# Sparse expert stage of a two-layer decoder: order of the gathered tiles, 128-row bias operands, work behind the last tile

## The edit

- The bias product's operands get 128 rows (the added ones are zero) in place of 40.
- `rank` and `inverse` come directly behind `top2`; the eight shared steps that stood between and around them follow.
- The transposes of a pair of tiles stand two tiles earlier in the list: those of pair q + 1 ahead of `rup` of tile 2q. GpSimd still gathers tile i + 8 after the scatter of tile i.
- The shared expert's last eight `down` steps and the four `gT`/`bias` pairs move from between the tiles to behind the last one.
- The bias rows are loaded and split on GpSimd in the stage before; the inverse permutation is one number per slot (its sign tells first or second choice) in place of two; the read-back has four buffers in place of two.

```diff
-        for x in shared[:FT]:
+        put("rank", h=1)
+        put("inverse", h=1)
+        for x in shared[:2 * FT]:
             put(*x)
-        put("rank", h=1)
-        for x in shared[FT:2 * FT]:
-            put(*x)
-        put("inverse", h=1)
...
         extra = [(x, 0) for x in shared]
+        put("gathered", 0, h=1)
         for i in range(TILES + LAG):
-            if i % 2 == 0 and i < TILES:
-                put("gathered", i // 2, h=1)
+            if i % 2 == 0 and i + 2 < TILES:
+                put("gathered", i // 2 + 1, h=1)
             if i < TILES:
                 put("rup", i)
             if i >= LAG:
                 put("rdown", i - LAG)
-            if i % 4 == 2 and side:
-                put(*side[0][0], h=side[0][1])
-                side = side[1:]
-            elif i > LAG and extra:
-                put(*extra[0][0])
-                extra = extra[1:]
         for x, h in side + extra:
             put(*x, h=h)
         for b in range(B):
             put("final", b)
...
-        of_expert = sb("of_expert", [BROWS + E - 1, TILES], F16)
-        b1r = sb("b1r", [BROWS + E - 1, F], F16)
+        of_expert = sb("of_expert", [P, TILES], F16)
+        b1r = sb("b1r", [P, F], F16)
...
-            load_back(0)
-            load_back(1)
+            for b in range(B):
+                load_back(b)
             for b in range(B):
                 sp.wait_ge(sem("final_summed"), b + 1)
-                if b + 2 < B:
-                    load_back(b + 2)
                 sp.dma_start(tokens(a["out"], b), x[:, b * QT:(b + 1) * QT, :]).then_inc(sem("stored"), 16)
...
                 if kind == "rdown":
                     i, = args
                     pool.wait_ge(sem("mx_read"), routed_down(i))
+                    if not i:
+                        pool.wait_ge(sem("targets_known"), 1)
                     eng.indirect_dma_start(routed[:, :], bass.IndirectOffsetOnAxis(ap=target[:, i:i + 1], axis=0),
                                            ry[:, i % NY, :], None).then_inc(sem(f"routed_stored{i % NY}"), 16)
...
                     for k in range(PAIRS):
                         if k % NT == 0:
                             pe.wait_ge(sem("placed"), k // NT + 1)
-                        last = mm(o[:, 0:2 * TILES], slots16[:, k, :], tiles16[:, k].rearrange("p v i -> p (v i)"),
-                                  start=k == 0, stop=k == PAIRS - 1)
+                        last = mm(o[:, 0:TILES], slots16[:, k, :], tiles16[:, k, :], start=k == 0, stop=k == PAIRS - 1)
...
-                        mm(out, b1r[:, tile(ft)], of_expert[:, i:i + 1].to_broadcast([BROWS + E - 1, P]), start=True, stop=False)
+                        mm(out, b1r[:, tile(ft)], of_expert[:, i:i + 1].to_broadcast([P, P]), start=True, stop=False)
```

More of the change, by code:

```diff
@@ L60 @@
 CONSTS = ([("ident", P), ("cos", S), ("sin", S), ("headmask", J), ("tri", P), ("pick", E),
-           ("tok", NT), ("spare", TILES), ("tileno", TILES), ("expert", 1)]
+           ("spare", TILES), ("tileno", TILES), ("expert", 1)]
           + [(f"or{k}", 3) for k in BITS])
 CONSTS16 = [("id16", P), ("selkh", P), ("selkl", P), ("irep", J * C), ("selm0", J * C), ("selm1", H1 * C),
-            ("slotno", P), ("tileno", TILES), ("tok", NT)]
+            ("slotno", P), ("tileno", TILES), ("tok", PAIRS)]
 def offsets(cols):
@@ L620, in build @@
         at16 = PAIRS * P // 2
-        tiles16 = words[:, at16:at16 + PAIRS * TILES].bitcast(F16).rearrange("p (k v i) -> p k v i", k=PAIRS, v=2)
+        tiles16 = words[:, at16:at16 + PAIRS * TILES // 2].bitcast(F16).rearrange("p (k i) -> p k i", k=PAIRS)
         rhid = words[:, 0:NR * S].rearrange("p (n s) -> p n s", n=NR)
@@ L630, in build @@
         ry = cf[:].rearrange("p (n d) -> p n d", n=NY)
-        back = wf[:, 0:2 * 2 * QT * D].rearrange("p (n k t d) -> p n k t d", n=2, k=2, t=QT)
-        b1f = ou[:].rearrange("p a s -> p (a s)")[:, 0:F]
+        back = [part.rearrange("p (k t d) -> p k t d", k=2, t=QT) for part in
+                (wf[:, 0:2 * S], wf[:, 2 * S:4 * S], on_words[:, 4 * S:6 * S], on_words[:, 6 * S:8 * S])]
         words_w = (ks[:].rearrange("p n s -> p (n s)"), qs[:].rearrange("p n s -> p (n s)"))
@@ L899, in _ @@
                         .then_inc(sem(f"tokens_stored{b}"), 16)
[L900 to L904, removed]
                 if key == ("inverse",):
@@ L923, in load_back @@
                     rows = routed[(k + 1) * NT * P + b * S:(k + 1) * NT * P + (b + 1) * S]
-                    sp.dma_start(back[:, b % 2, k], rows.rearrange("(t p) d -> p t d", p=P))\
-                        .then_inc(sem(f"back_loaded{b % 2}{k}"), 16)
-            load_back(0)
-            load_back(1)
+                    sp.dma_start(back[b][:, k], rows.rearrange("(t p) d -> p t d", p=P))\
+                        .then_inc(sem(f"back_loaded{b}{k}"), 16)
+            for b in range(B):
+                load_back(b)
             for b in range(B):
                 sp.wait_ge(sem("final_summed"), b + 1)
-                if b + 2 < B:
-                    load_back(b + 2)
                 sp.dma_start(tokens(a["out"], b), x[:, b * QT:(b + 1) * QT, :]).then_inc(sem("stored"), 16)
@@ L960, in prepare @@
                     pool.wait_ge(sem("mx_filled"), at[("down", FFN0, E, B - 1, QT - 1)]["mx"] + 1)
+                if not e:
+                    for half in (0, 32):
+                        eng.dma_start(w1f[half:half + E, :], a["b1r"]).then_inc(sem("b1_loaded"), 16)
+                    pool.wait_ge(sem("b1_loaded"), 32)
+                    high = w2f[:].bitcast(F16)[:, 0:F]
+                    eng.tensor_copy(b1r[0:E, :], w1f[0:E, :]).then_inc(sem("bias_split"), 1)
+                    eng.tensor_copy(high[32:32 + E, :], w1f[32:32 + E, :]).then_inc(sem("bias_split"), 1)
+                    pool.wait_ge(sem("bias_split"), 2)
+                    eng.tensor_tensor(b1r[32:32 + E, :], w1f[32:32 + E, :], high[32:32 + E, :], ALU.subtract)\
+                       .then_inc(sem("bias_split"), 1)
+                    pool.wait_ge(sem("bias_split"), 3)
                 eng.dma_start(w1f[:], a["w1"][1, e + 1]).then_inc(sem("expert_loaded"), 16)
@@ L1016, in _ @@
                         eng.memset(b1r[:], 0.0).then_inc(sem("b1_cleared"), 1)
+                        pool.wait_ge(sem("b1_cleared"), 1)
                         eng.memset(gT[:], 0.0).then_inc(sem("gT_set"), 1)
@@ L1551, in _ @@
                     helper_read(pe, helper_of["gathered", i // 2])
-                    once("bias_split", 2)
+                    once("bias_split", 3)
                     once("experts_known", 1)
@@ L1864, in _ @@
                     link(eng.scalar_tensor_tensor(slot_in[:], slot_tile[:], -float(P), slots, ALU.mult, ALU.add))
[L1865 to L1878, removed]
+                    rows = P
                     by_tile = words[0:rows, at16 + PAIRS * TILES:at16 + PAIRS * TILES + E * TILES]\
@@ L1887, in _ @@
                     dve.sem_inc(sem("experts_known"), 1)
+                    for k in range(2):
+                        part_k = slice(k * NT, (k + 1) * NT)
+                        eng.tensor_tensor(slots16[:, part_k, :], c16("slotno").unsqueeze(1).to_broadcast([P, NT, P]),
+                                          slot_in[:, part_k].unsqueeze(2).to_broadcast([P, NT, P]), ALU.is_equal)
+                        link(eng.tensor_tensor(tiles16[:, part_k, :], c16("tileno").unsqueeze(1).to_broadcast([P, NT, TILES]),
+                                               slot_tile[:, part_k].unsqueeze(2).to_broadcast([P, NT, TILES]), ALU.is_equal))
+                        eng.tensor_tensor(tiles16[:, part_k, :], tiles16[:, part_k, :],
+                                          c16("tok")[:, part_k].unsqueeze(2).to_broadcast([P, NT, TILES]), ALU.mult)\
+                           .then_inc(sem("placed"), 1)
@@ L1888, in _ @@
                 elif kind == "inverse":
                     helper_filled(dve, hb)
-                    tok, kind_of = o[:, 0:TILES], o[:, TILES:2 * TILES]
-                    link(eng.tensor_copy(source[:], tok), False)
+                    place = o[:, 0:TILES]
                     spare = lg[:].rearrange("p t e -> p (t e)")
-                    link(eng.scalar_tensor_tensor(spare[:, 0:TILES], kind_of, 0.0, cst("spare"), ALU.is_equal, ALU.mult), False)
-                    eng.tensor_copy(spare[:, TILES:2 * TILES], tok)
@@ L1895, in _ @@
-                    link(eng.tensor_scalar(expert_of[:], kind_of, float(NT * P), None, ALU.mult))
-                    link(eng.tensor_tensor(expert_of[:], expert_of[:], spare[:, TILES:2 * TILES], ALU.add))
-                    eng.tensor_tensor(target[:], expert_of[:], spare[:, 0:TILES], ALU.add).then_inc(read_sem(hb), 1)
-                    helper_read(dve, hb)
-                    dve.sem_inc(sem("slots_known"), 1)
-                    dve.wait_ge(sem("b1_loaded"), 32)
-                    dve.wait_ge(sem("b1_cleared"), 1)
@@ L1903, in _ @@
```

(21 more changed lines are left out.)

## The program it belongs to

```python
def _mlp(x, w1, b1, w2, b2):
    h = jax.nn.gelu(jnp.einsum('bsd,di->bsi', x, w1) + b1)
    return jnp.einsum('bsi,id->bsd', h, w2) + b2
router_probs = jax.nn.softmax(jnp.einsum('bsd,de->bse', x, gate_w) + gate_b, axis=-1)
expert_values, expert_indices = jax.lax.top_k(router_probs, k=TOP_K)
expert_values = expert_values / (jnp.sum(expert_values, axis=-1, keepdims=True) + 1e-09)
h = jax.nn.gelu(jnp.einsum('bsd,edi->bsei', x, ew1) + eb1)
all_outputs = jnp.einsum('bsei,eid->bsed', h, ew2) + eb2
...
moe_out = jnp.einsum('bse,bsed->bsd', weights_E, all_outputs)
return x + _mlp(x, sh_w1, sh_b1, sh_w2, sh_b2) + moe_out
```

## Baseline

| what | value |
| --- | --- |
| time, median of 3 runs | 1222.3 us (1216.99 to 1236.61) |
| profiled execution: its time, its span | 1223.82 us, 1222.0 us |
| busy in the span: PE, DVE, ACT, POOL | 83%, 64%, 58%, 29% |
| first and last bias product of a gathered tile | 1055.3 and 1195.4 us |
| 1020 to 1040 us: PE busy, granted clock | 8.82 us, 0.70 |
| 1040 to 1060 us: PE busy, granted clock | 6.55 us, 0.50 |
| 1060 to 1080 us: PE busy, granted clock | 17.10 us, 0.60 |
| 1120 to 1140 us: PE busy, granted clock, DMA share | 16.73 us, 1.00, 0.66 |
| routing on DVE, steps `top2` to the tiles' experts known | about 1024 to 1043 us |
| first gather issued, first transposes | 1049.31 and 1053.64 us |

### One profiled run, no edit

One profiled execution on the slowest core, in us unless ns is written; L12 is line 12 of the kernel. 1 busy time (PEld: TensorE's weight loads), 2 busy tenths in 40 slices (PEclk: granted clock), 3 DMA queues, 4 the chain that ended last, 5 costly groups with the idle time before them and its releaser, 6 DMA issues.

```text
span 1222.0 us, 23967 instructions
## 1 busy us (share of the span) xinstructions
PE 1019.8 (83%) x8098; PEld 531.0 (43%) x8098; DVE 786.8 (64%) x1872; ACT 702.8 (58%) x1277; POOL 348.7 (29%) x370
## 2 busy tenths in 40 slices
PE   3988888988999788999978898888798985588882
PEld 1122222224554455777633222222266764366661
DVE  3778788854553677776757887888266539433334
ACT  1466766875667565788844776777644435133330
POOL 5000201121001453565522511152100000256642
PEclk7588998998999799999988998999899988589976
DMA  6030102001110000010010310221000000356654
GB/s 217 1 101 5 49 10 70 19 1 53 35 34 3 18 19 18 19 28 28 19 44 14 100 53 31 66 90 58 19 1 10 10 10 10 95 155 190 202 163 142
DMA packets 50409, 67.48 MB, mean 55 GB/s; under 512 B 6614, under 2 KB 33527, under 8 KB 50100
## 3 DMA queue, kind: packets, MB, share of 16 engines
q1 hardware_dynamic: 44980, 52.44, 14.4%
q0 software_dynamic: 5312, 13.51, 3.6%
HBM read 49.21 MB, written 17.24 MB: 54 GB/s over the span
## 4 chain that ended last, share of the span: by engine, by line
PE 56%; DVE 13%; issue 6%; ACT 4%; DMA 3%; POOL 2%; SPq 1%; POOLq 0%; DVEq 0%; ACTq 0%
PE pv L1400 7%; PE small L1274 5%; PE mx L1346 5%; PE small L1276 4%; PE small L1275 4%; PE mx L1274 3%; DVE mneg L1702 3%; PE mx L1276 3%; PE mx L1275 3%; PE small L1376 3%; PE small L1557 2%; PE small L1407 1%; PE small L1435 1%; DVE xn L1660 1%; PE mx L1495 1%
## 5 line engine op out<-in xcount | busy, mean ns | idle before, releaser
L1156 ACT ACTIVATE pt<-small 128x512 f32<-128x512 f32 (+1 forms) x608 | 330.7, 598 | 177.1 <-PE small L1376 105.4
L1702 DVE TENSOR_REDUCE mneg<-mx 128x1 f16<-128x512 f32 x512 | 323.0, 686 | 77.7 <-PE mx L1346 76.0
L1346 PE MATMUL mx<-ks,qs 32*128 32x512 f16 x512 | 136.6, 415 | 50.2 <-DVE mneg L1702 32.2
L1206 ACT ACTIVATE pt<-small,b 128x512 f32<-128x512 f32 x160 | 109.7, 688 | 80.7 <-PE small L1276 72.7
L1400 PE MATMUL pv<-pt,va 128*32 128x512 f32 x1024 | 151.9, 668 | 3.2 <-ACT pt L1156 3.0
L1376 PE MATMUL small<-qm,ks 32*128 32x512 f16 x512 | 127.5, 402 | 7.4 <-ACT pt L1156 7.3
L1346 PEld LDWEIGHTS mx<-ks,qs 32*128 32x128 f16 x512 | 32.3, 92 | 228.7 <-issue 206.9
L988 POOL TENSOR_TENSOR rstd<-veps,minus_half 128x4 f32<-128x4 f32 x24 | 24.7, 1030 | 367.0 <-DVE veps L1649 367.0
L779 POOL TENSOR_TENSOR cross<-pt,cross 128x512 f16<-128x512 f32 x54 | 63.9, 1185 | 72.4 <-ACT cross L1079 43.7
L1274 PE MATMUL mx<-w2h,cross 128*128 128x128 f16 x432 | 81.0, 224 | 2.7 <-DVE mneg L1702 1.7
L1275 PE MATMUL mx<-w2l,cross 128*128 128x128 f16 x432 | 80.8, 224 | 0.0
(11 more groups left out here) (301 smaller groups left out, 2364.7 us busy)
## 6 DMA issues: line engine op xcount, KB each, us to landing
ks<-halves SPq DMA_DIRECT2D x26, 256.0 KB, 2.7
qs<-halves SPq DMA_DIRECT2D x26, 256.0 KB
qs<-planes SPq DMA_DIRECT2D x48, 128.0 KB, 2.2
planes<-ch SPq DMA_DIRECT2D x40, 128.0 KB, 2.4
w1f<-halves SPq DMA_DIRECT2D x13, 256.0 KB
w2f<-halves SPq DMA_DIRECT2D x13, 256.0 KB
w1f<-in_w SPq DMA_DIRECT2D x10, 256.0 KB, 2.8
w2f<-in_w SPq DMA_DIRECT2D x10, 256.0 KB, 2.7
```

The costliest lines, as they stand in the source:

```text
L1156: eng.activation(pt[0:rows, t % NPT, :], small[0:rows, score_bank[u], :], ACT.Exp, scale=scale)\
L1206: eng.activation(hid[:, unit % 2, ft, :], small[:, score_bank[u], :], ACT.Gelu_apprx_tanh, bias=b1[:, int(ph == FFN1), e, ft:ft + 1]).then ...
L1346: mm(mx[:, u % NMX, :], qs[r, slot_of[ph, n], tile(qt)], ks[r, ks_slot[ph, n], :], start=True, stop=True)\
L1702: eng.tensor_reduce(mneg[:, n % 2, qt, r:r + 1], mx[:, u % NMX, :], AX.X, ALU.max, negate=True)\
```

## Measured

Run time went up by 1.8%.

The changed kernel takes 1247.68 us (median of 4 runs, 1244.34 to 1252.53) against 1226.13 us for the kernel before on the same chip: ratio 1.0176, 95% interval 1.0121 to 1.0232, some 21.6 us slower. The profiled execution took 1244.34 us, its span is 1242.5 us.

The account below looks back on a forecast made before the run. Late gathers, not TensorE, were to bound the loop at 8.2 us a pair. Base 1222, loop +7, earlier routing -2, end +4, shorter landings -2 gave 1229 us, range 1198 to 1258 us.

Parts of the forecast that it names:

- the new pace of the loop: Between the gathered tiles: a pair waits for a gather issued one tile before its transposes; 8.2 us a pair.
- the cost of the end: Behind the last tile: products and biases of 16 to 20 us, partly covered, less buffer savings; 4 us more.
- each change of the operands' row count: TensorE between gathered tiles: changing from 128 rows to 40 or back costs 0.16 us against 0.06, eight times a tile.
- The circle of gather and products: In the loop: products 1.7, copy 0.6, scatter and gap 1.3 to 1.5, landing 3.3, signal 0.4; 7.5 us at full clock.
- The sum for the loop: Over the gathered tiles: 15 x 8.2 + 15 at the head + 11 at the end = 149 us, 7 more than before.
- about 12 us of cover: Behind the loop: scatter and read-back leave about 12 us beside which moved products and biases of 16 to 20 us run.
- The early routing: Before the loop: routing placed earlier saves about 2 us.
- The relief of the DMA engines: Gather landings: less load on the DMA engines may shorten them by 2 us in all.
- the base: Whole kernel: the time before the change, 1222 us, to which the predicted differences were added.
- the strongest way to a slower time: In the loop: clock stays at 1.2 GHz, a tile's products take 3.2 us, the pair 9.2; 1250 us in all.
- TensorE's own need: In the loop: with row changes, copy waits and some 12 us of shared work gone, about 3.5 us a pair.
- the slow case: In the loop at 1.2 GHz throughout: products 3.2 us a tile, pair 9.2 us, time 1250 us.

## Review

### Why the prediction was right in direction and short in size

Predicted were 1229 us, with a range of 1198 to 1258, and most weight on no change beyond 2%, then on slower. The mechanism that was named as the new pace of the loop is the one that the runs show; what was too small is mainly the cost of the end. Measured were 1247.68 us, 1.0176 times the kernel before (1.0121 to 1.0232).

**The main cause of the loss.** The changed kernel transposes each pair of gathered tiles two tiles earlier, but issues their gathers no earlier. TensorE walks through the list of steps in order, so it stands at the transposes until a gather that was issued behind the products of only one tile before has landed: 15 waits, 60.5 us in all. With the gathers alone issued three tiles sooner, and nothing else of the changed kernel touched, the time fell from 1247.68 to 1192.51 us; with the transposes put back alone it fell to 1191.85 us. Put into the kernel before as the only change, the transposes ahead made it 1.0232 times slower (1.0161 to 1.0303). So this one part costs 28.5 us there and about 56 us in the changed kernel. The late gathers bring both kernels to nearly the same pace, 9.2 and 8.8 us a pair by the starts of the transposes; without them a pair takes 7.2 us in the one and 5.2 in the other, so there is more to lose in the other. Not all of the cost is waiting: the granted clock over the changed kernel's loop is 0.82, against 0.97 with the transposes put back and 0.92 with the gathers issued sooner, and TensorE is busy 17 to 18 us longer with the same products (88.8 us against 70.5 and 72.1).

**The gain it hides.** The prediction took 0.1 us for each change of the operands' row count from 128 to 40 or back, eight times a tile, 31 us in all. With the 128 rows alone the kernel before went from 1228.1 to 1197.15 us (0.9755, 0.9695 to 0.9816), and the bias product's step in the chain from 0.16 to 0.06 us. The term was right; that it came out to the microsecond is luck, since the interval spans 23 to 37 us and the granted clock of the loop rose as well, from 0.87 to 0.96. The Trainium skill, TensorEngine Tiling (Array Packing), section Key Properties, says that changing the tiling mode drains TensorE. The traces show a cost of 0.1 us at each change of the row count, which would fit; whether 40 rows put the array into another mode they don't show. The Trainium skill, TensorE: Matmul & The Clock Gate, section Why this matters for your kernels, says in its table that a single matmul of 32 rows takes the time of one of 128. For 40 rows the trace agrees with that in the matmul's own duration (226 and 219 ns in the median); between neighbours of 128 rows the step is 0.16 against 0.06 us, and there the measurement decides.

**The circle of gather and products, right in kind, 0.6 us short a pair.** Predicted were 8.2 us a pair: 7.5 at full clock (products 1.7, copy 0.6, scatter and gap 1.3 to 1.5, landing and signal 3.7), and 0.7 for a lower clock. Three pairs read in the trace give 3.3 us from the transposes to the scatter, 1.6 to the gather, 3.8 to the next transposes, 8.7 us in all. Over all rounds it is 8.8 us. The landing was right (3.7 against 3.8 us); the products with their copy were mis-sized: 2.3 us at full clock and 3.0 with the allowance, against 3.3 measured, at a granted clock of 0.82 over the loop. Even the round at full clock took 2.58 us to the scatter: the transposes themselves, 0.25 us before the first product, were no term of the sum. The sum for the loop, 15 us at its head, 15 pairs of 8.2 us and 11 us at its end, made 149 us, and 149.3 were measured. That is partly luck: it was 17.2 us, 14 rounds of 8.8 us and 8.9 us. The loop before was read as 142 us and lasts 140.1, so the loop grew by 9.2 us where 7 were predicted. The Trainium skill, DMA: Bandwidth & Descriptors, Anatomy of one DMA, gives a GpSimd-issued transfer some 2.0 us of fixed cost; the gathers here landed in 2.5 us at the least and 3.2 in the median, so that figure would have been too short to plan with here.

**The end, mis-sized: +11 us where +4 were predicted.** The step that failed is that the scatter and read-back leave about 12 us of cover for the products and biases behind the last tile. The 12 us ran from a scatter at 1198.88 us to the end of the second read-back at 1210.73. But the moved work stands ahead of the first final sum, and before the change that one starts 7.8 us after the last tile's result is copied (1200.29 to 1208.08 us). The moved work took 19.4 us as read (16 to 20 predicted), so 11.6 us were uncovered; the four read-back buffers gave 1.4 us back, and 0.8 us more passed between the last bias product and the last copy. With the work put back between the tiles of the changed kernel the end fell from 37.6 to 24.8 us and the time to 1225.25 us, that of the kernel before (0.9986, 0.9939 to 1.0033).

**The early routing, -2 us predicted, -2.6 measured from its own start.** From the first instruction of the routing to the first gather 27.8 us became 22.6, and to the first bias product 33.8 became 31.2: the eight shared steps now stand in between. The first bias product still starts 0.3 us later, because in the profiled executions the routing began at 1024.4 us after the change and at 1021.5 before. Other kernels with the same work up to there began it at 1019.6 to 1027.7 us, so whether the change delays it is open.

**The relief of the DMA engines, -2 us predicted.** It is not shown: the landing's median went from 3.3 to 3.2 us, its maximum from 4.7 to 6.5 us, and the loop reached the 149 us that were predicted without it.

The prediction was 18.7 us short. In the traces 7 us of that are the end, 2 the loop before, 2 the relief that isn't seen and some 2 the routing's later start. About 4 more are the base: the prediction was counted from 1222 us, and the median of the kernel before is 1226.13 us. The last us is that the medians lie 21.6 us apart and the spans 20.5.

The clock at 1.2 GHz through the loop was named as the strongest way to a slower time; the granted clock was 0.82 over the loop, not 0.50. The low clock came with the late gathers (0.97 with the transposes put back). How much of their cost is the clock's and how much the wait's own, no run separates.

Two of its side sums don't add up, and the 1229 us rest on neither. TensorE's own need was put at 3.5 us a pair; its own terms leave 4.0 (7.3 us a pair, less 2.7 for row changes and copy wait, less 0.6 for the moved work), and the trace with the transposes put back shows 3.6 (70.5 us busy for 19.5 pairs). And the slow case, products of 3.2 us in place of 1.7, makes 9.0 us a pair by its own terms, not 9.2, and some 1241 us, not 1250.

### What to carry to other kernels

Moving a consumer ahead in an in-order queue is only worth something if its producer's issue moves ahead by as much: count, in steps of the loop, the distance from the issue of a transfer to its wait, and hold its full way (the instructions ahead of it, the issue, the landing) against the time of those steps. Here that way was 5.4 us from the start of the scatter to the next transposes: with a distance of three tiles 8.4 us of waits at the transposes were left in the whole loop, with a distance of one 60.5 us, and moving one issue by three steps was worth 55 us. Work moved from inside a loop to behind it is free only up to the moment at which what follows could have started; and a small operand that differs from its neighbours in row count should be padded if it comes often.

### What the runs showed of the hardware that was not expected

- The steps at a change of row count show up in the time (31 us, 23 to 37 by the interval, for 156 bias products with a change ahead of and behind each, 0.1 us a change in the chain), though each matmul's listed duration hardly differs (226 and 219 ns).
- GpSimd issues a scatter and a gather back to back in 2.6 us a tile with gaps of 0.3 us, and a loop of 39 tiles so bounded takes 90.4 us at a DMA share of 0.81 and 252 GB/s; before the change the loop took 140.1 us at 0.56 and 166 GB/s.
- A wait on an indirect DMA can stand in the trace as "issue", with no releaser named: 60.5 us of the changed kernel did, and only the timeline of GpSimd and the run with earlier gathers gave it its name.
- The granted clock fell with the late gathers. With the transposes ahead as the only change to the kernel before, its waits in the loop grew by only 7 us (21.2 to 27.9 us at the places listed), its busy time by 22.6 us, at a granted clock of 0.71 in place of 0.87.
- Shared work of 12 us put back between the tiles did not lengthen a loop that waits for gathers (149.3 to 144.9 us).
